# Graph attention over 16 batches: own job tables for the last batch, with its denominators, mask seeds and output projection reordered

### Which function is being tuned?

```python
# x (16, 512, 256) f32, adj (16, 512, 512) int32; 8 heads of 32
q, k, v = heads(x @ Wq), heads(x @ Wk), heads(x @ Wv)
scores = einsum('bhnd,bhmd->bhnm', q, k) / sqrt(32)
scores = where(adj.astype(bool)[:, None], scores, -inf)
attn = softmax(scores, axis=-1)
out = einsum('bhnm,bhmd->bhnd', attn, v)
out = relu(out.transpose(0, 2, 1, 3).reshape(b, n, d)) @ Wo
result = layernorm(x + out)
```

### What does the change do?

Each table gets five versions: for the periods before the batches (two), for the steady ones, for the period of the last batch, and for the one after it; the first three hold the jobs that the old table did there. What differs in the last batch:

- `probs_times_v` follows each quad of PV with four matmuls by ones into `ps_s`, free by then, in both groups; GpSimd sums nothing and `denominators` does nothing there.
- VectorE makes the seeds of tiles 10 to 31, not ScalarE.
- `normalise` of `attn_t` runs on VectorE, not GpSimd.
- `project_out_first` runs the group 0 half of the output projection, issued behind the last PV; `project_out` then adds group 1's half.
- Of the last four row blocks ScalarE normalises one and VectorE three.
- The residual of the last batch is loaded into `adj_in`, not `y`, so it doesn't wait for the store before.

```diff
+EXTRA_LAST = [(-1, "den", 1, 0, -1), (-1, "max_t", 1, 0, 0), (1, "pv", 0, 0, 0), (2, "pv", 0, 1, 0),
+              (4, "out", 0, 0, -1), (7, "out", 0, 1, -1), (8, "out", 1, 0, -1), (9, "pv", 0, 2, 0),
+              (10, "out", 1, 1, -1), (11, "pv", 0, 3, 0), (15, "pv", 1, 0, 0), (17, "den", 0, 0, 0),
+              (18, "pv", 1, 1, 0), (23, "pv", 1, 2, 0), (23, "pv", 1, 3, 0), (24, "out_first", 0, 0, 0),
+              (24, "out_first", 1, 0, 0), (30, "den", 1, 0, 0)]
+EXTRA_END = [(2, "out", 0, 0, -1), (12, "out", 0, 1, -1), (19, "out", 1, 0, -1), (26, "out", 1, 1, -1)]
+SCALAR_EXTRA_LAST = [(-1, "evac", 1, -1), (1, "max_t", 1, 0), (12, "evac", 0, 0), (21, "rows", 0, -1),
+                     (25, "rows", 1, -1), (28, "rows", 2, -1), (29, "rows", 3, -1)]
+SCALAR_EXTRA_END = [(0, "evac", 1, -1), (9, "rows", 0, -1)]
+GPSIMD_EXTRA_LAST = [(9, "attn", 1, -1), (12, "rstd", 0, -1)]
+VECTOR_EXTRA_LAST = [(-1, "turn", 1, -1), (1, "invert", 1, -1), (1, "spread", 1, -1), (8, "out", 0, -1),
+                     (8, "stats", 0, -1), (9, "out", 1, -1), (11, "stats", 1, -1), (16, "turn", 0, 0),
+                     (16, "mean", 0, -1), (18, "shift", 0, -1), (20, "invert", 0, 0), (26, "spread", 0, 0),
+                     (26, "attn", 0, 0)]
+VECTOR_EXTRA_END = [(-1, "turn", 1, -1), (2, "invert", 1, -1), (7, "spread", 1, -1), (7, "attn", 1, -1),
+                    (9, "out", 0, -1), (10, "out", 1, -1), (11, "stats", 0, -1), (12, "stats", 1, -1),
+                    (17, "mean", 0, -1), (26, "shift", 0, -1), (31, "rows", 1, -1), (31, "rows", 2, -1),
+                    (31, "rows", 3, -1)]
...
+        def by_dve(b, n):
+            return b.off == B - 1 and n >= LEAD + AHEAD
...
             def probs_times_v(b, g, t):
...
+                for i in range(HG):
+                    mm = pe.matmul(bank_of("den", g, b)[i * DK:(i + 1) * DK, :], ones[:, :],
+                                   probs_t[:, slot_of(g, t), i, :], start=(t == 0), stop=(t == NT - 1))
                 mm.then_inc(pv_ready, 1)
...
+            def project_out_first(b, u, _, bank):
...
+                for i in range(2):
+                    t = 2 * u + i
+                    pe.matmul(bank[:, i * D:(i + 1) * D], attn_t[0][:, t * P:(t + 1) * P], w_o[:, 0, :],
+                              start=(i == 0), stop=False, skip_group_check=True)
...
-                for g in range(G):
+                for g in range(1 if in_parts(b) else 0, G):
...
+            def seed(b, n):
+                if by_dve(b, n) and seeds_before(n + 1) > seeds_before(n):
+                    dve.wait_ge(probs_ready, b.count(TILES, bank_before(n) + 1))
+                    dve.tensor_copy(ps_st[n % ST_BANKS][:, :], mask_t[b.parity][:, place(n)[1], :]).then_inc(late_seeded, 1)
...
+            def normalise(b, g):
+                dve.wait_ge(pv_copied, b.count(2, g + 1))
+                dve.wait_ge(inv_den_made, b.count(2, g + 1))
+                dve.tensor_tensor(attn_t[g][:, :], attn_t[g][:, :], inv_t[:, :], ALU.mult).then_inc(attn_ready, 1)
...
+            def normalise_row(b, t):
+                if in_parts(b):
+                    dve.wait_ge(shift_made, b.count(1, 1))
+                    dve.tensor_scalar(y_of(b)[:, t, :], y_of(b)[:, t, :], rstd[:, t:t + 1], shift[:, t:t + 1],
+                                      ALU.mult, ALU.add).then_inc(normed, 1)
```

More of the change, by code:

```diff
@@ L77, in tile_at, with timed @@
     return b.plus(n // TILES), n % TILES
[L80 to L93, removed]
+def timed(name, b):
+    first, second, steady, last, end = TABLES[name]
+    if b.off < 0:
+        return first if b.off < -1 else second
+    if b.off < B - 1:
+        return steady
+    return last if b.off == B - 1 else end
 def wait(eng, sem, value):
@@ L120 @@
              ("adj", 0, 3), ("residual", 0, 0)]
+SYNC_JOBS_FIRST = [("x", 1, 2), ("adj", 1, 2), ("pack", 0, 2), ("x", 0, 3), ("adj", 0, 3)]
+SYNC_JOBS_SECOND = [("x", 1, 2), ("pack", 1, 1), ("turn", 0, 1), ("turn", 1, 1), ("turn", 2, 1), ("adj", 1, 2),
+                    ("turn", 3, 1), ("max", 0, 1), ("pack", 0, 2), ("x", 0, 3), ("adj", 0, 3)]
+SYNC_JOBS_LAST = []
+SYNC_JOBS_END = [("max", 1, -1), ("residual", 0, -1), ("store", 0, -2), ("store", 0, -1)]
 EXTRA = [(0, "den", 1, 0, -1), (1, "pv", 0, 0, 0), (1, "max_t", 1, 0, 0), (1, "x_t", 0, 0, 2), (2, "pv", 0, 1, 0),
@@ L135 @@
                 (31, "qk", 3, 2)]
+SCALAR_EXTRA_FIRST = [(2, "x_t", 0, 2), (9, "x_t", 1, 2), (12, "qk", 0, 2), (14, "qk", 1, 2)]
+SCALAR_EXTRA_SECOND = [(-1, "x_t", 0, 2), (-1, "x_t", 1, 2), (-1, "v", 0, 1), (-1, "v", 1, 1), (0, "qk", 2, 1),
+                       (2, "qk", 3, 1), (12, "qk", 0, 2), (14, "qk", 1, 2), (17, "max_t", 0, 1), (28, "qk", 2, 2),
+                       (31, "qk", 3, 2)]
+SCALAR_EXTRA_LAST = [(-1, "evac", 1, -1), (1, "max_t", 1, 0), (12, "evac", 0, 0), (21, "rows", 0, -1),
+                     (25, "rows", 1, -1), (28, "rows", 2, -1), (29, "rows", 3, -1)]
+SCALAR_EXTRA_END = [(0, "evac", 1, -1), (9, "rows", 0, -1)]
 GPSIMD_EXTRA = [(0, "attn", 1, -1), (10, "rstd", 0, -1), (17, "attn", 0, 0)]
+GPSIMD_EXTRA_FIRST = []
+GPSIMD_EXTRA_SECOND = []
+GPSIMD_EXTRA_LAST = [(9, "attn", 1, -1), (12, "rstd", 0, -1)]
+GPSIMD_EXTRA_END = [(19, "rstd", 0, -1)]
 VECTOR_EXTRA = [(0, "turn", 1, -1), (1, "invert", 1, -1), (1, "spread", 1, -1), (2, "x_t", 0, 2), (8, "out", 0, -1),
@@ L143 @@
                 (25, "mask", 3, 2), (31, "qk", 2, 2), (31, "qk", 3, 2)]
+VECTOR_EXTRA_FIRST = [(2, "x_t", 0, 2), (9, "x_t", 1, 2), (12, "mask", 0, 2), (12, "mask", 1, 2), (13, "qk", 0, 2),
+                      (15, "qk", 1, 2), (21, "mask", 2, 2), (25, "mask", 3, 2)]
+VECTOR_EXTRA_SECOND = [(-1, "x_t", 0, 2), (-1, "x_t", 1, 2), (0, "qk", 2, 1), (2, "qk", 3, 1), (12, "mask", 0, 2),
+                       (12, "mask", 1, 2), (13, "qk", 0, 2), (15, "qk", 1, 2), (21, "mask", 2, 2),
+                       (25, "mask", 3, 2), (31, "qk", 2, 2), (31, "qk", 3, 2)]
+VECTOR_EXTRA_LAST = [(-1, "turn", 1, -1), (1, "invert", 1, -1), (1, "spread", 1, -1), (8, "out", 0, -1),
[6 more added lines that the diff above has]
+                    (31, "rows", 3, -1)]
+TABLES = {"EXTRA": (EXTRA_FIRST, EXTRA_SECOND, EXTRA, EXTRA_LAST, EXTRA_END),
+          "SCALAR_EXTRA": (SCALAR_EXTRA_FIRST, SCALAR_EXTRA_SECOND, SCALAR_EXTRA, SCALAR_EXTRA_LAST, SCALAR_EXTRA_END),
+          "GPSIMD_EXTRA": (GPSIMD_EXTRA_FIRST, GPSIMD_EXTRA_SECOND, GPSIMD_EXTRA, GPSIMD_EXTRA_LAST, GPSIMD_EXTRA_END),
+          "VECTOR_EXTRA": (VECTOR_EXTRA_FIRST, VECTOR_EXTRA_SECOND, VECTOR_EXTRA, VECTOR_EXTRA_LAST, VECTOR_EXTRA_END),
+          "SYNC_JOBS": (SYNC_JOBS_FIRST, SYNC_JOBS_SECOND, SYNC_JOBS, SYNC_JOBS_LAST, SYNC_JOBS_END)}
 def graph_attention(nc, x, adj, wq, wk, wv, wo, out):
@@ L208, in graph_attention @@
         residual_loaded = sem("residual_loaded")
+        last_residual_loaded = sem("last_residual_loaded")
         packs_laid = [[sem(f"packs_laid{p}{g}") for g in range(G)] for p in range(2)]
@@ L222, in graph_attention @@
         pv_ready = sem("pv_ready")
+        last_pv_ready = sem("last_pv_ready")
         mask_seeded = sem("mask_seeded")
+        late_seeded = sem("late_seeded")
         w_hi_made = sem("w_hi_made")
@@ L262, in seeds_before, with in_parts @@
             return sum(i % (2 * NT) in SEEDED for i in range(n))
+        def by_dve(b, n):
+            return b.off == B - 1 and n >= LEAD + AHEAD
+        def in_parts(b):
+            return b.off == B - 1
         def slot_of(g, t):
@@ L281, in among_first, with y_of, sums_alone @@
             return b.off < 2
+        def y_of(b):
+            if b.off < B - 1:
+                return y[:, :, :]
+            return adj_in[:, :, :].bitcast(F32).rearrange("p a (t d) -> p (a t) d", d=D)
         def x_in_of(b, half):
             return y[:, 2 - 2 * b.off:4 - 2 * b.off, :] if half == 1 and among_first(b) else x_in[:, :, :]
-        def sums_alone(b, g):
-            return b.off == B - 1 and g == G - 1
+        def sums_alone(b):
+            return b.off == B - 1
         def bank_number(job, part):
@@ L294, in own_bank @@
         def own_bank(job, b):
-            return job == "qk" and b.off == 0
+            return job == "qk" and b.off == 0 or job == "den" and sums_alone(b)
         def bank_of(job, part, b):
+            if job == "den" and own_bank(job, b):
+                return ps_s[part]
             if own_bank(job, b):
@@ L308, in wait_short_bank @@
             while period.off > FIRST:
-                in_bank = [(j, p, r) for _, j, p, piece, r in timed(EXTRA, period)
+                in_bank = [(j, p, r) for _, j, p, piece, r in timed("EXTRA", period)
                            if (j, p, r) in SHORT and piece == 0 and bank_number(j, p) == bank
@@ L360, in load_residual @@
             def load_residual(b, _):
-                wait_apart(sp, out_stored, b.count(16, 0), sp_passed)
-                sp.dma_start(y[:, :, :], x_v[b.index]).then_inc(residual_loaded, 16)
+                if b.off < B - 1:
```

(96 more changed lines are left out.)

9 lines of the change are left out of this document (6 added, 3 removed), and 3 rows, old and new, of the table EXTRA_SECOND.

### What does the profiler show before the change?

One profiled execution on the slowest core, in us unless ns is written; L12 is line 12 of the kernel. 1 busy time (PEld: TensorE's weight loads), 2 busy tenths in 40 slices (PEclk: granted clock), 3 DMA queues, 4 the chain that ended last, 5 costly groups with the idle time before them and its releaser, 6 DMA issues.

```text
span 736.2 us, 12529 instructions
## 1 busy us (share of the span) xinstructions
PE 694.9 (94%) x3672; PEld 408.7 (56%) x3672; DVE 568.6 (77%) x1477; ACT 597.9 (81%) x1156; POOL 534.7 (73%) x430
## 2 busy tenths in 40 slices
PE   7789999999999999999999999999999999999983
PEld 6454556555655555566555555665565556555422
DVE  3687788888888888788888978788897888887412
ACT  3159888989898898989888898979889898989871
POOL 4008887868788787878888787878878787988821
PEclk9789999999999999999999999999999999999896
DMA  7767664546648565675757566665846567480101
GB/s 224 168 165 138 140 161 116 172 109 173 158 105 205 121 185 109 168 145 129 181 123 198 110 169 127 157 153 122 215 106 179 105 187 150 96 169 4 58 30 57
DMA packets 98947, 102.80 MB, mean 140 GB/s; under 512 B 40000, under 2 KB 66112, under 8 KB 98880
## 3 DMA queue, kind: packets, MB, share of 16 engines
q1 hardware_dynamic: 97792, 100.95, 57.8%
q10 hardware_dynamic: 1088, 1.05, 0.4%
HBM read 34.60 MB, written 8.39 MB: 58 GB/s over the span
## 4 chain that ended last, share of the span: by engine, by line
PE 80%; DVE 7%; ACT 5%; issue 4%; DMA 2%; POOL 1%; SPq 0%; ACTq 0%; POOLq 0%; DVEq 0%
PE ps_st L423 17%; PE ps_pv L439 16%; PE ps_s L406 15%; PE ps_short L473 9%; PE ps_short L503 7%; PE ps_short L486 6%; DVE ps_s L642 5%; PE ps_short L452 4%; PE ps_st L427 3%; ACT probs_t L554 2%; PE ps_short L462 2%; ACT ps_st L564 2%; DVE lo_q L656 1%; PE ps_short L493 1%; DMA k_pack<-lo_k 1%
## 5 line engine op out<-in xcount | busy, mean ns | idle before, releaser
L642 DVE CUSTOM_DVE_ANT_0 ps_s<-ps_s,mask 128x512 f32<-128x512 f32 x512 | 352.1, 699 | 105.3 <-PE ps_s L406 101.2
L554 ACT ACTIVATE probs_t<-ps_st 128x512 f32<-128x512 f32 x512 | 304.4, 600 | 76.8 <-PE ps_st L423 61.6
L751 POOL TENSOR_TENSOR probs_sum<-probs_sum,probs_t 128x512 f32<-128x512 f32 x248 | 315.6, 1302 | 12.7 <-ACT probs_t L554 8.2
L406 PE MATMUL ps_s<-k_pack,q_pack 96*128 96x512 f32 x512 | 230.9, 452 | 11.7 <-DVE row_max L642 10.6
L564 ACT CAST ps_st<-mask_t 128x512 f32<-128x512 bf16 x384 | 229.3, 597 | 3.1 <-DMA mask_t<-mask 0.7
L423 PE MATMUL ps_st<-q_pack,k_pack 97*128 97x512 f32 x512 | 225.4, 443 | 5.2 <-ACT ps_st L564 5.2
L751 POOL TENSOR_TENSOR probs_sum<-probs_t 128x512 f32<-128x512 f32 x124 | 155.0, 1279 | 94.4 <-ACT probs_t L554 94.4
L423 PEld LDWEIGHTS ps_st<-q_pack,k_pack 97*128 97x128 f32 x512 | 97.5, 191 | 107.3 <-ACT ps_st L564 48.0
L439 PE MATMUL ps_pv<-probs_t,v_sb 128*32 128x512 f32 x1024 | 129.7, 601 | 0.7 <-ACT attn_t L593 0.7
L406 PEld LDWEIGHTS ps_s<-k_pack,q_pack 96*128 96x128 f32 x512 | 100.2, 196 | 34.8 <-DVE row_max L642 21.6
L642 DVE DVE_READ_ACCUMULATOR2_ANT row_max<- 128x1 f32 x512 | 72.1, 141 | 0.0
(11 more groups left out here) (97 smaller groups left out, 722.2 us busy)
## 6 DMA issues: line engine op xcount, KB each, us to landing
adj_in<-in_adj SPq DMA_DIRECT2D x32, 512.0 KB, 4.1
q_pack<-hi_q SPq DMA_DIRECT2D x64, 256.0 KB, 4.2
k_pack<-hi_k SPq DMA_DIRECT2D x64, 256.0 KB, 5.5
q_pack<-lo_q SPq DMA_DIRECT2D x32, 256.0 KB, 3.7
k_pack<-lo_k SPq DMA_DIRECT2D x32, 256.0 KB, 5.9
y<-in_x SPq DMA_DIRECT2D x16, 512.0 KB, 3.7
out<-y SPq DMA_DIRECT2D x16, 512.0 KB, 3.4
x_in<-in_x SPq DMA_DIRECT2D x30, 256.0 KB, 3.3
```

The source lines that it names most:

```text
L406: pe.matmul(ps_s[n % 2][:, :], q_pack[b.parity][0:ROWS, g * HG + i, t * P:(t + 1) * P], k_pack[b.parity][0:ROWS, g * HG + i, :], start=Tru ...
L554: act.activation(probs_t[:, slot_of(g, t), i, :], ps_st[n % ST_BANKS][:, :], ACT.Exp, scale=SCALE).then_inc(probs_ready, 1)
L642: dve.tensor_tensor_reduce(ps_s[n % 2][:, :], ps_s[n % 2][:, :], mask[b.parity][:, t, :], 1.0, -3.0e38, ALU.add, ALU.max, row_max[b.parity ...
L751: ins = pool.tensor_tensor(probs_sum[g][:, i, :], so_far[:, i, :], probs_t[:, slot_of(g, t), i, :], ALU.add)
```

### How fast was the old version?

| what | number |
|---|---|
| time, median of 3 (lowest to highest) | 734.59 us (734.48 to 735.07) |
| the profiled execution: its own time, its span | 738.1 us, 736.2 us |
| busy over the span: PE, PEld, DVE, ACT, POOL | 94%, 56%, 77%, 81%, 73% |
| chain that ended last: PE, DVE, ACT, issue | 80%, 7%, 5%, 4% |
| ACT seed (L564), mean of one | 597 ns |
| ACT exponential (L554), mean of one | 600 ns |
| POOL normalise of `attn_t` (L762), mean of one | 1280 ns |
| DVE residual add 128x512 (L689), at 724.27 and 727.17 us | 0.69 us each |
| DVE row statistics (L694), two at 725.00 and two at 727.90 us | 0.75 us a pair |

### What happened to the run time?

Run time went down by 1.0%.

The changed kernel takes 727.13 us (median of 4, 725.13 to 728.76) where the kernel before, beside it, takes 734.54 us (733.51 to 735.07): a ratio of 0.990, with a 95% interval of 0.9873 to 0.9927, so 7.4 us less. The profiled executions differ by more: 728.76 us with a span of 727.0 us, against 738.1 us with a span of 736.2 us.

The account below looks back on a forecast made before the run. ScalarE paced the last period, then TensorE would; only the last 50 us could change. Gains 0.6 + 4.2 - 0.75 + 1 - 0.3 = 4.75 us gave 729.8 us, range 727.5 to 732.6 us.

Parts of the forecast that it names:

- The term for the last period: Last batch up to its denominators: they end on average 0.3 us later, within a microsecond of 717.0 us.
- the one for the end: Behind the last denominators: normalising 0.6, projection 4.2, statistics -0.75 and row blocks 1 us, forecast at 5.05 us saved.
- The step that failed: Last batch up to its last score tile: added ones matmuls make TensorE the limit, tile about 2 us later.
- The prediction's own terms: Last period on TensorE: ones matmuls of six quads 5.4 us, less 1.0 us, into about 3.3 us idle time.
- normalising on VectorE: Behind the last denominators: about 0.7 us on VectorE instead of 1.28 us on GpSimd, giving 0.6 us.
- the projection: Last output projection: half runs in idle time, the rest takes 3.3 or 1.9 us, not 6.65; 4.2 us saved likely.
- the statistics behind the second add with the row blocks: After the projection: statistics of both halves lose 0.75 us, three row blocks beside ScalarE save about 1 us.
- The clock of the projection: Remaining half projection: 3.3 us at half clock or 1.9 us at 1.00, so 3.3 to 4.8 us saved.
- The way to the other side: Last period becomes waits between VectorE's seeds, TensorE and ScalarE: 5 us later there, no gain, about 735 us; no own chance.

Follow-up runs that it names:

- the two timed comparisons: Changed kernel against the kernel before: 727.13 against 734.54 us, ratio 0.990; timed again beside the new end alone, ratio 0.9912, some 6.5 us less.

### Why was the prediction wrong?

The measured 727.13 us lies 0.4 us below the range, and the gain is 7.4 us instead of 4.75. The direction was right, and so were the mechanisms of the end. The term for the last period had the wrong sign, and the one for the end was 0.8 us too small. The last period is meant here up to the last turn, the transpose by which VectorE begins with the last denominators; the end is what follows, up to the issue of the last store.

- The step that failed: "TensorE becomes the limit there, and I expect the last score tile about 2 us later", and with it the denominators 0.3 us later. From the first multiplication by V (the first PV quad) of the last batch the last score tiles were done 0.32 us later (23.10 against 22.78 us), and behind them the last two quads with their ones matmuls took 3.71 us against 5.43 us, as forecast (3.7 and 5.4). So, from that mark, the last turn came 1.40 us earlier, not 0.3 us later. TensorE did become the limit: it was idle for 0.36 us of 23.10. But the 3.3 us of idle time were filled almost whole, and its busy time grew by 3.3 us, not by the 4.4 us of the matmuls added there. The prediction's own terms, 4.4 us of new work into 3.3 us of idle time, give 1.1 us; the 2 us had no row behind them. With the seeds alone put back on ScalarE the last turn was 2.53 us later, and the last score tile 25.63 us behind the first PV quad, against 22.78 us in the kernel before and 23.36 us with the old tables and the new end: the 2 us that I expected are near what the ones matmuls cost while ScalarE still makes the seeds. That is what I mis-sized: the move of the seeds to VectorE.
- The busy time was no sum of fixed costs: with the seeds on ScalarE the same instructions of TensorE were busy for 23.76 us, with them on VectorE for 22.74 us. In the trace of the kernel before, a score matmul behind a wait is recorded with 0.50 us, while three in a row near 679 us start 0.23 us apart. The Trainium skill, "Perfetto Trace Analysis", section "Identifying the Most-Contended Engine", calls matmul busy time no good measure of the headroom, because pipelined instructions look smaller in the trace; the 23.76 and 22.74 us of this case agree.
- The end, forecast at 5.05 us, gave 5.84 us: 15.84 us from the last turn to the last store became 10.00 us. Its terms: normalising on VectorE, forecast 0.6 us, gave 0.70 (3.37 to 2.67 us up to the projection); the projection, forecast 4.2 us, gave 4.65 (6.75 to 2.10 us from its start to the second residual add); the statistics behind the second add with the row blocks, forecast 1 - 0.75 = 0.25 us, gave 0.49 (5.72 to 5.23 us).
- The clock of the projection was the open choice between 3.3 and 4.8 us; it stayed at 1.00. With the same matmuls ahead written to a bank that nobody reads, the whole projection also ran at 1.00, in 3.72 us; with nothing ahead it started at 0.50 after 2.8 us of idle and took 5.36 us. The Trainium skill, "TensorE: Matmul & The Clock Gate", section "What's actually happening", says that the slow clock is the default and activity releases it; both runs agree.
- The way to the other side, a chain of waits in which the ones matmuls stand in full, did not come: taking 1.8 us of them out of the middle and putting them behind the last PV made the stretch up to the last two quads 0.36 us shorter and the whole up to the last turn 1.78 us longer.

The main cause of the measured 7.4 us is the end of the last batch: with that end alone the kernel took 0.9938 of the time before, 4.5 us less (3.1 to 6.0), and its tail was 5.84 us shorter, as in the changed kernel. Most of it is the last projection, 6.65 us before and 1.99 us now: 1.73 us for doing half ahead, and 1.73 us from keeping TensorE busy instead of leaving it idle 2.8 us. The rest, 4.65 - 1.73 - 1.73 = 1.2 us, is not shown by a run of its own; before, the idle time was longer, 3.4 us, and the projection behind it ran at a mean clock of 0.55.

The other part is the last period, and what it gives depends on the clock. Just ahead of it the granted clock fell to 0.50, for some 3.4 or some 6.8 us, or not at all, differently from execution to execution. From ScalarE's last normalised row block of the period before to the last turn, the old job tables took 34.65 us in a profile with the longer fall and, with the new end behind them, 34.54 us in one with the shorter; the changed kernel took 33.26 and 31.77 us. That is 1.39 us gained in the one and 2.77 us in the other: TensorE, no longer waiting for ScalarE and GpSimd, can use the clock. The seeds carry it: put back on ScalarE alone, with the shorter fall, they made the stretch 34.42 us. With the end's 5.84 us that makes 7.2 to 8.6 us, against the 7.4 and 6.5 us of the two timed comparisons.

What stays open: GpSimd's sums, which left the last batch too, were not tried alone. In the kernel before, the normalising of the batch before stood behind 4.97 us of them, and TensorE's projection was held up by 0.57 us, with the new end alone by 1.15 us.

### What carries over to other kernels?

Work that fits in the wait ahead of a final dependent stage pays twice: once for itself, and once because the stage then starts at the full clock; here each was 1.73 us. Before matmuls are added to an engine that looks 88% busy, ask whether its waits are another engine's queue: moving that queue's work (16 seeds) was worth 2.53 us and made room for the matmuls. And before two profiles are compared, see that the granted clock was the same not only between the marks but also ahead of them: at full clock the old tables took 28.21 us behind a long fall of the clock and 28.78 us behind a short one, and the changed kernel's gain up to the last turn was 1.39 or 2.77 us by that fall.

### What did the runs show of the hardware?

- Eight projection matmuls that nobody used kept the clock at 1.00 and made the tail shorter than leaving them out did: 11.73 us against 13.46 us.
- Where TensorE is the limit and its clock full, the machine repeats to hundredths: first PV quad to last turn took 26.81, 26.80, 26.82 and 26.80 us in the changed kernel (two profiles), with the projection behind, and with the unused matmuls, while whole executions of the changed kernel spread over 725.13 to 728.76 us.
- Near 680 us the granted clock fell to 0.50, for some 6.8 us in the profile before and the second profile after, for some 3.4 us in the first profile after and in three of the experiments, and not at all in the two kernels with a whole projection behind, whose programs are the same up to there. What sets it off there was not tried.
- A bfloat16 mask of 128x512 copied into PSUM takes 0.68 us on VectorE (666 to 696 ns) and 0.60 us on ScalarE, so the seeds moved at nearly the same price each.
